# Edge counts by sorted key straight into the adjacency of a graph kernel

**Trace summary.** How to read it: one execution, slowest core, us unless ns; L and a number is a source line. 1 busy time by engine, 2 the same in 40 slices (tenths; PEclk the granted TensorE clock), 3 DMA queues, 4 the chain that set the end, 5 groups by cost and what they waited for, 6 DMA issues and landing times.

```text
span 998.0 us, 15944 instructions
## 1 busy us (share of the span) xinstructions
PE 978.0 (98%) x5726; PEld 792.6 (79%) x5726; DVE 597.3 (60%) x1280; ACT 312.3 (31%) x890; POOL 67.5 (7%) x135
## 2 busy tenths in 40 slices
PE   8999999999999999999899999999999999999998
PEld 6777678999999999986566666666998557988895
DVE  8987899999999999996233238551111111432422
ACT  3444354655565566444101112221111111101101
POOL 2100000000000000123122210000000000000000
PEclk9999999999999999999999999999999999999999
DMA  6000010111111111008582439114001003411002
GB/s 164 2 1 1 1 57 18 36 39 39 43 45 46 48 45 38 14 22 293 167 324 96 152 148 302 56 51 147 1 1 47 1 1 89 113 32 31 16 16 64
DMA packets 40172, 70.00 MB, mean 70 GB/s; under 512 B 21103, under 2 KB 25205, under 8 KB 39602
## 3 DMA queue, kind: packets, MB, share of 16 engines
q1 hardware_dynamic: 37423, 58.81, 18.7%
q0 software_dynamic: 2080, 10.23, 3.0%
q10 hardware_dynamic: 611, 0.20, 0.1%
HBM read 50.10 MB, written 19.12 MB: 69 GB/s over the span
## 4 chain that ended last, share of the span: by engine, by line
PE 89%; DVE 7%; issue 1%; ACT 1%; DMA 1%; POOL 0%; DVEq 0%; SPq 0%; POOLq 0%
PE O L983 19%; PE pw L1161 16%; PE pw L1225 7%; PE pa L1190 7%; PE pc L851 7%; PE O L980 7%; PE ph L1076 5%; PE py L1100 5%; PE pw L1254 4%; PE pa L1237 4%; PE pf L816 2%; DVE ohs_a L1645 2%; PE pt L1149 1%; PE pf L851 1%; DVE ohd L1642 1%
## 5 line engine op out<-in xcount | busy, mean ns | idle before, releaser
L983 PE MATMUL O<-X,masks 125*125 125x260 f32 x1200 | 276.6, 329 | 0.0
L980 PE MATMUL O<-X,CSR 125*125 125x130 f32 x1080 | 244.6, 227 | 0.0
L983 PEld LDWEIGHTS O<-X,masks 125*125 125x125 f32 x1200 | 221.3, 187 | 0.1
L1838 DVE SCALAR_TENSOR_TENSOR masks<-a2b,NA,CSR 125x375 fp32r<-125x375 f32 (+1 forms) x360 | 211.6, 650 | 5.6 <-PE O L983 4.3
L980 PEld LDWEIGHTS O<-X,CSR 125*125 125x125 f32 x1080 | 203.6, 189 | 0.0
L2103 DVE SCALAR_TENSOR_TENSOR UL<-pw,dinv,UH 125x768 fp32r<-125x768 f32 x20 | 20.4, 1018 | 107.7 <-ACT UH L1564 107.7
L1161 PE MATMUL pw<-W 128*125 128x384 f32 x240 | 79.1, 486 | 0.8 <-ACT W L1557 0.8
L851 PE MATMUL pc<-ohs_a,ohd 125*125 125x512 f16 x375 | 77.4, 345 | 0.8 <-DVE ohs_a L1645 0.8
L1161 PE MATMUL pw<-region,xr_or_h 128*125 128x384 f32 x240 | 77.6, 486 | 0.0
L1161 PEld LDWEIGHTS pw<-region,xr_or_h 128*125 128x125 f32 x240 | 45.0, 188 | 32.1
L1645 DVE TENSOR_SCALAR ohs_a<-iota,srcf 125x1250 f16<-125x1250 f16 x128 | 69.6, 544 | 0.0
(11 more groups left out here) (259 smaller groups left out, 1434.4 us busy)
## 6 DMA issues: line engine op xcount, KB each, us to landing
a2b<-a_rows SPq DMA_DIRECT2D x12, 610.4 KB
W<-in_L_ffn_W SPq DMA_DIRECT2D x4, 1152.0 KB, 6.5
WM<-in_L_ffn_W SPq DMA_DIRECT2D x4, 1152.0 KB, 10.2
xr_or_h<-in_x SPq DMA_DIRECT2D x10, 336.0 KB
XH<-in_x SPq DMA_DIRECT2D x12, 280.0 KB
z_rows<-region SPq DMA_DIRECT2D x10, 336.0 KB
region<-y_rows SPq DMA_DIRECT2D x10, 336.0 KB
x_rows<-xr_or_h SPq DMA_DIRECT2D x10, 336.0 KB
```

The costliest lines, as they stand in the source:

```text
L980: nc.tensor.matmul(O[0:P, bank, d - d0, 2 * DP:4 * DP], CSR[:, s, d * P:(d + 1) * P], X[:, buf, s, 4:6, :].rearrange("p k d -> p (k d)"), ...
L983: ins = nc.tensor.matmul(O[0:P, bank, d - d0, 0:4 * DP], kept, X[:, buf, s, 0:4, :].rearrange("p k d -> p (k d)"), start=s == 0, stop=s == ...
L1838: nc.vector.scalar_tensor_tensor(masks[:, s, 0:(d1 - d0) * P], a2b[:, buf, d0 * P:d1 * P], NA1[:, s, bass.ds(h, 1)], CSR[:, s, d0 * P:d1 * ...
```

**Old kernel.**

| | before |
|---|---|
| time, median of 3 | 999.81 us (998.71 to 1001.49) |
| profiled execution, span | 998.0 us |
| TensorE busy | 978.0 us (98%) |
| VectorE busy | 597.3 us (60%) |
| ScalarE busy | 312.3 us (31%) |
| granted TensorE clock | full in all 40 slices |

**Computes.**

```python
src = jnp.concatenate([_s, _d, _loop]); dst = jnp.concatenate([_d, _s, _loop])
_o = jnp.argsort(dst, stable=True); src = src[_o]; dst = dst[_o]
...
x = x + gat(layernorm(x), src, dst, ...)        # 12 heads: softmax over the edges of a node
x = x + routed_ffn(layernorm(x), ...)           # 4 experts, the best one per node
x = x + gcn(layernorm(x), src, dst, ...)        # deg = segment_sum(1, dst); norm = rsqrt(deg)
x = x + ffn(layernorm(x), ...)
```

**Patch.** The edge's key is destination times 10 plus source tile, so it is sorted up to its last digit. A chunk of 125 edges is now counted once, as a product of the one-hot of the source's place within its tile (128 columns, `ohw`) and a one-hot over a window of 416 keys (`ohk`), cut where a bank of 500 keys (50 destinations) ends; four banks are in use in turn. ScalarE copies a full bank to `CSR`, reading it in the other order of its two digits. The degrees come out of head 0: two columns of ones stand beside the rows, so head 0's plain products are 132 columns wide. Slots are 8.5 chunks, and the other work's places in the order move to fit 170 steps.

```diff
-EPT = EC // NT
-PRE, WIN = 2, 21
...
+PERIOD = EC // NT
+CSTEP = 74
+WK = 416
+LEFT = 172
+BD = 50
+BK = BD * NT
+NBK = N // BD
+KRING = 4
...
+def first_key(c):
+    return N * (c // PERIOD) + CSTEP * (c % PERIOD) - LEFT
+
+def key_pieces(c):
+    lo, hi = max(0, first_key(c)), min(NBK * BK, first_key(c) + WK)
+    return [(b, max(lo, b * BK), min(hi, (b + 1) * BK)) for b in range(lo // BK, (hi - 1) // BK + 1)]
...
-        SLOT_START = [(k * WIN + 1) // 2 - PRE for k in range(2 * NT + 2)]
+        SLOT_START = [(17 * k) // 2 for k in range(NT + 2)]
...
-                    for lo, hi in COLS:
-                        ins = nc.tensor.matmul(counts_of(t)[:, lo:hi], ohd[:, n % RING, :], ohs(t * EPT + c)[:, lo:hi],
-                                               start=c == FIRST[t], stop=c == LAST[t])
+                def count(c):
+                    pe.wait_ge(s_oh, c + 1)
+                    for b, lo, hi in key_pieces(c):
+                        if c == FIRST[b] and b >= KRING:
+                            pe.wait_ge(s_blk, b - KRING + 1)
+                        ins = nc.tensor.matmul(pc[:, b % KRING, lo - b * BK:hi - b * BK], ohw[:, c % RING, :],
+                                               ohk[:, c % RING, lo - first_key(c):hi - first_key(c)],
+                                               start=c == FIRST[b], stop=c == LAST[b], skip_group_check=True)
                     ins.then_inc(s_ohf, 1)
...
-                def turn_counts(t, g):
...
-                def turn_last_counts(g):
...
-                    nc.scalar.activation(CD[:, 0:N], counts_of(t)[:, 0:N], ACT.Copy,
-                                         accum_out=deg[:, t:t + 1]).then_inc(s_cd, 1)
...
+                def copy_block(b):
+                    act.wait_ge(s_ohf, LAST[b] + 1)
+                    nc.scalar.copy(CSR[:, :, b * BD:(b + 1) * BD],
+                                   pc[0:P, b % KRING, 0:BK].rearrange("p (n s) -> p s n", s=NT)).then_inc(s_blk, 1)
...
-                    ins = nc.vector.tensor_scalar(ohd[:, n % RING, :], iota[:, t * P:(t + 1) * P],
-                                                  dstf[:, g:g + 1], None, ALU.is_equal)
-                    if not built:
-                        ins = nc.vector.tensor_scalar(ohs(g), iota[:, :], srcf[:, g:g + 1], None, ALU.is_equal)
+                    nc.vector.tensor_scalar(ohw[:, c % RING, :], iota[:, 0:128], within_f[:, c:c + 1], None, ALU.is_equal)
+                    nc.vector.tensor_scalar(ohk[:, c % RING, :], iota[:, 0:WK], keyf[:, c:c + 1], None,
+                                            ALU.is_equal).then_inc(s_oh, 1)
...
+                        if degrees:
+                            nc.scalar.copy(deg[:, d0:d1], O[0:P, bank, 0:d1 - d0, 4 * DP])
```

More of the change, by code:

```diff
@@ L24 @@
 EC = E // P
-EPT = EC // NT
-PRE, WIN = 2, 21
[L27 to L30, removed]
+PERIOD = EC // NT
[6 more added lines that the diff above has]
+KRING = 4
+ROUND = 1.5 * 2.0 ** 23
 ST = 128
@@ L176, in program @@
         edge = ExitStack()
-        srcf = sb(edge, "srcf", [P, ECP])
-        dstf = sb(edge, "dstf", [P, ECP])
+        srcf = sb(edge, "srcf", [P, EC])
+        dstf = sb(edge, "dstf", [P, EC])
         iota = sb(edge, "iota", [P, N], F16)
@@ L183, in program @@
         low = sb(early, "low", [128, NT * 6 * ROOM])
-        ohs_a = sb(early, "ohs_a", [P, 6, N], F16)
-        sb(early, "unused", [128, NT * 6 * ROOM - 6 * N // 2])
+        sb(early, "unused", [128, NT * 6 * ROOM])
         zz = sb(early, "zz", [128, 2 * NT * ROOM + 2 * N])
@@ L190, in program @@
             side = sb(aside, "side", [128, NT * 6 * ROOM])
-        X = sb(heads, "X", [P, 2, NT * 6 * ROOM], F32R)[:, :, 0:NT * 6 * DP].rearrange(
-            "p b (t k d) -> p b t k d", t=NT, k=6)
+        X_rows = sb(heads, "X", [P, 2, NT, 6 * ROOM], F32R)
+        X = X_rows[:, :, :, 0:6 * DP].rearrange("p b t (k d) -> p b t k d", k=6)
         T12 = sb(heads, "T12", [P, 2, NT * ROOM])[:, :, 0:NT * DP].rearrange("p b (t d) -> p b t d", t=NT)
@@ L240, in program @@
         bound = in_low(2250, P, 2 * EC, "p (r c) -> p r c", r=2)
+        start_i = in_low(2980, P, EC).bitcast(I32)
+        startf = in_low(3150, P, EC)
+        tile_f = in_low(3320, P, EC)
         wdup = in_low(2590, DH, 4 * DH, "o (n c d) -> o n c d", n=2, c=2)
@@ L245, in program @@
         ZT_first = zz[:, 2 * D:2 * D + 2 * KF * P].rearrange("p (j k n) -> p j k n", j=2, k=KF)
+        ohw = sb(s1, "ohw", [P, RING, 128], F16)
+        ohk = sb(s1, "ohk", [P, RING, WK], F16)
         WB = sb(s1, "WB", [128, KF, 260])
[L247 to L251, removed]
+        keyf = sb(s1, "keyf", [P, EC])
+        within_f = sb(s1, "within_f", [P, EC])
+        sb(s1, "unused_counts", [P, 824 - 2 * EC])
         ar_first = sb(s1, "ar0", [2 * H, N])
-        outside = sb(s1, "outside", [P, 3])
+        outside = sb(s1, "outside", [P, 2])
         outside1 = sb(s1, "outside1", [P, 1])
         outs = sb(s1, "outs", [1, 1])
-        last_deg = sb(s1, "last_deg", [P, 3])
         most = sb(s1, "most", [P, H])
@@ L261, in program @@
         cd = sb(s1, "cd", [H, H + 1])
-        pc = ps(s1, "pc", [128, 3 * BANK])
-        pct = ps(s1, "pct", [128, BANK])
         pzt = ps(s1, "pzt", [128, BANK])
         pf = ps(s1, "pf", [128, 3, BANK])
+        pc = ps(s1, "pc", [128, KRING, BANK])
+        pct = pc[:, KRING - 1, :]
         s_w, s_e = sem("w_in"), sem("edges_in")
         s_const, s_ident, s_number = sem("constants"), sem("identity"), sem("numbers")
-        s_edge0 = sem("edge_padding")
         s_et, s_ef, s_sd = sem("edge_transposed"), sem("edge_float"), sem("edges_by_lane")
@@ L277, in program @@
         s_oh, s_ohf = sem("onehots"), sem("onehots_used")
[L278 to L283, removed]
-        SLOT_START = [(k * WIN + 1) // 2 - PRE for k in range(2 * NT + 2)]
[L285 to L297, removed]
+        s_blk, s_one = sem("count_blocks_copied"), sem("ones_beside_products")
+        n_const = 5
+        FIRST = [min(c for c in range(EC) if any(x[0] == b for x in key_pieces(c))) for b in range(NBK)]
+        LAST = [max(c for c in range(EC) if any(x[0] == b for x in key_pieces(c))) for b in range(NBK)]
+        SLOT_START = [(17 * k) // 2 for k in range(NT + 2)]
         def slot_of(n):
@@ L306, in node_tile, with blocks_before @@
             return i if 0 <= i < NT else None
[L308 to L314, removed]
+        def blocks_before(d):
+            return -(-d * P // BD)
         def edge_rows(w):
@@ L688, in _ @@
                 nc.gpsimd.iota(iota_i, [[1, N]], base=0, channel_multiplier=0).then_inc(s_number, 1)
+                nc.gpsimd.iota(start_i.rearrange("p (t c) -> p t c", t=NT), [[N, NT], [CSTEP, PERIOD]], base=-LEFT,
+                               channel_multiplier=0).then_inc(s_number, 1)
                 nc.gpsimd.memset(ident[:, :], 0.0).then_inc(s_ident, 1)
@@ L704, in _ @@
                 nc.gpsimd.memset(onesr[:, :], 1.0).then_inc(s_const, 1)
-                for row, lo, hi, node in bounds:
-                    nc.gpsimd.memset(bound[:, row, lo:hi], float(node)).then_inc(s_const, 1)
                 for t in range(3, NT):
                     answer_inverse_sqrt(pool, rstd[:, t:t + 1])
+                pool.wait_ge(s_out, 1)
+                pool.wait_ge(s_v, 1)
+                nc.gpsimd.memset(X_rows[:, 0, :, 6 * DP:6 * ROOM].bitcast(F32), 1.0).then_inc(s_one, 1)
                 def inverse_deviation_of(pool, t):
@@ L872, in bounds_spread @@
                                      start=True, stop=True).then_inc(s_cb, 1)
-                for n, (t, c) in enumerate(STEPS):
+                for n in range(EC):
                     k, at = slot_of(n)
@@ L886, in _ @@
                             turn_z(k - 1, 1)
-                        if at == 5:
+                        if at == 4:
                             project(k - 1, 0)
-                    if n == STEP_OF[SINGLE, FIRST[SINGLE]]:
+                    if n == 96:
                         scores_turned()
-                    if n == 143:
+                    if n == 108:
                         bounds_spread()
-                    if t and c in TURN:
-                        turn_counts(t - 1, TURN[c])
-                    if n == 180:
+                    if n == 150:
                         pe.wait_ge(s_dif, 1)
@@ L898, in _ @@
                         pe.sem_inc(s_mf, NT)
-                    count(t, c)
-                pe.wait_ge(s_ctf, 3 * (NT - 1))
+                    count(n)
+                pe.wait_ge(s_ar, 3)
                 def turn_z(t):
@@ L965, in head @@
                     def head(h, buf, first=False):
+                        plain_end = 4 * DP + 2 * first
                         pe.wait_ge(s_xn, h + 1)
@@ L970, in head @@
                             pe.wait_ge(s_ev, JOBS * h + g + 1)
+                            if first and g == 0:
+                                pe.wait_ge(s_blk, blocks_before(d1))
+                                pe.wait_ge(s_one, 1)
```

(155 more changed lines are left out.)

14 lines of the change are left out of this document (removed).

**Effect.** Run time went down by 4.7%.

| | before | after |
|---|---|---|
| time, median | 999.91 us (4 runs) | 953.90 us (4 runs) |
| ratio to before | | 0.9533 (0.9518 to 0.9549) |
| profiled execution, span | 998.0 us | 950.7 us |
| TensorE busy | 978.0 us | 911.7 us |
| VectorE busy | 597.3 us | 552.3 us |

The kernel is 46.0 us faster. Where that lies is read from three places in the two traces. The first fence is the trace before. Its first row is from the chain of waits (start us, us, engine, tile, line): VectorE takes the extremes of the attention scores (`most`), where the slots have ended. The others are from the timeline (start us, us, engine, line, operation, operands, count): VectorE makes the ten masks of head 0's first group, and TensorE begins with them.

A forecast was written before the change was run, and what follows sets the result against it. TensorE paces the counting stage; relieved, the pace passes to VectorE and the TensorE-ScalarE chain. Ten slots end near 83 us, head 0 follows at 122 us; 166 - 123 = 43 us saved gives 957 us, 8 in 10 between 943 and 973.

The forecast's parts named there:

- The main cause: Counting stage: TensorE set the pace; 206 steps of three products go, 170 chunks of 416 columns replace them.
- its saving from 166 us: Counting stage, the first 166 us or so: shortened to 123 us, so 43 us saved.
- the stretch up to head 0: Behind the slots: 31 us of chunks, 7 us of VectorE's score work and 1 us of waits, ending at 122 us.
- A slot of the node pipeline: Node pipeline: 6.6 us a slot instead of 9.5, paced by VectorE and the chain between TensorE and ScalarE.
- The slots would end near 83 us: Node pipeline: ten slots of 6.6 us end near 83 us.
- 39 us of VectorE's work would follow: Between slots and head 0: 31 us of chunks, 7 us of score work, 1 us of waits.
- 77 chunks of 125 edges behind the slots: VectorE behind the slots: 77 chunks at 0.40 us each, 31 us.
- The compare of 416 columns: VectorE's compare against a key column: an estimated 0.24 us, at 0.26 ns a column; a chunk 0.40 us.
- The forecast's way to a slower kernel: VectorE's key compare runs at a quarter of the rate: 0.82 us a chunk, kernel about 1,025 us; slower 0.03.
- Head 0 would lose about 1 us: Start of head 0: about 1 us lost, since its masks can no longer be made while TensorE finishes counting.
- The heads and all behind them would stay as they were: Heads and everything after: TensorE's work, unchanged in time.
- the ring of four banks: Counting stage: ScalarE's copies read every tenth element and may hold up the four banks; less drastic, no size given.

**Why the forecast of 957 us came near, and which of its steps missed.**

The forecast was 957 us with a range of 943 to 973; measured were 953.9 us, 46.0 us less than before. The main cause is the one it named: TensorE streams 70 thousand columns for the counts instead of 206 x 1250 = 258 thousand. With products that add zeros put in until the columns were 266 thousand again, everything else left as changed, the kernel took 995.1 us: 41 of the 46 us came back. The 9 thousand columns too many are worth about 4 us (0.178 us per 417 columns before), so some 37 us are TensorE's columns alone. The 9 us or so that are left were not parted by a run. The products that turned the counts are gone, and TensorE was busy with them for 9.3 us ahead of head 0 and 1.1 us in it; ScalarE's second reading of the counts is gone too, but with every bank of counts read twice the kernel took 954.3 us, so little of the gain lies there.

The gain needs the narrower compares too, since VectorE is close behind. With the 416-wide compare made twice per chunk, and TensorE kept at full clock by products that add zeros, the kernel took 976.5 us: 22.6 us given back. This and the 37 us sum to more than 46 us because the stage goes at the pace of whichever is slower.

That the total came so near is in part luck: errors on both sides cancelled. The forecast counted its saving from 166 us, where head 0's first product stood at 164.6 us (1.4 us too much), and had the slots end 2.3 us too early; against that it made the stretch up to head 0 about 6.5 us too long, and it left out 1.8 us that the heads gained. The single steps:

**A slot of the node pipeline (the work on one tile of 125 nodes) would take 6.6 us instead of 9.5.** It took 6.77. The mechanism was right: the pace passes to the chain between TensorE and ScalarE, with VectorE behind. When one copy by ScalarE of 0.38 us, made twice per slot, was left out, the slot became 6.00 us long.

**The slots would end near 83 us, and 39 us of VectorE's work would follow.** They ended at 85.3 us, and VectorE's work behind them took 32.7 us. This is the term that was mis-sized. It counted 77 chunks of 125 edges behind the slots; VectorE had worked ahead while the slots waited for ScalarE, since the program puts the extremes of the scores behind its hundredth chunk, and 70 chunks were left, 28 us instead of 31. The other work took 32.7 - 28.0 = 4.7 us and not 8 with its waits. The groups of VectorE instructions in this stretch (count, busy us, mean ns, idle before):

```profile
L1575 DVE TENSOR_SCALAR ohk<-iota,keyf 125x416 f16<-125x416 f16 x70 | 22.2, 317 | 0.0
L1574 DVE TENSOR_SCALAR ohw<-iota,within_f 125x128 f16<-125x128 f16 x70 | 17.0, 243 | 0.2 <-PE pc L808 0.2
```

The mean of one is longer than its step in the chain, since neighbours overlap: 22.2 + 17.0 us for work that took 28 us. The forecast took its costs from steps in the chain, 0.40 us a chunk, and that is what was measured.

**The compare of 416 columns would take 0.24 us.** It took 0.24 us in the chain, against 0.16 us for 128 columns: with steps read to 0.01 us, 0.08 / 288 is about 0.28 ns a column. The forecast's way to a slower kernel, a compare at a quarter of the rate of before (0.26 ns a column), did not occur. The Trainium skill, "VectorE: DVE Perf Modes", section "Side-by-side: where the cycles go for N=2048 bf16", gives four elements a cycle at 0.96 GHz for an operation with one 16-bit source, elements side by side and all data in SBUF, an estimated 0.26 ns an element; the trace agrees within the rounding of the steps.

**Head 0 would lose about 1 us, since its masks could no longer be made while TensorE still counts.** The mechanism held, at about half the size. Before, VectorE began the first mask at 163.13 us, 1.45 us ahead of its product at 164.58 us, and TensorE was still counting. After the change the first mask stands behind the last compare, and TensorE is idle for 0.46 us before its product (the brackets of this timeline row: idle us, and what ended it):

```profile
118.84 0.35 PE L941 MATMUL O<-X,masks 125*125 125x260 f32 x1 [0.46 <-DVE masks L1752]
```

**The heads and all behind them would stay as they were.** This missed by a little: the heads took 275.1 instead of 276.9 us. Ten turning products of the last counts have left head 0, about 1 us of TensorE; whether that is the whole of it was not tried.

**ScalarE's copies, which read every tenth element of a bank, might hold up the ring of four banks in which the counts are summed.** They did not. A copy of 500 elements takes 591 ns, against 579 ns for the 500 elements read in order before, and with every bank read twice the kernel took 954.3 us.

**The granted clock of TensorE stood in no term of the forecast.** It cost the changed kernel little or nothing: with products of zeros put in until the clock stayed whole, it took 952.4 us. But the kernel is near a place where the clock costs much: with the compare made twice and nothing done for TensorE, the kernel took 993.3 us, 17 us more than with TensorE kept at work.

**What to carry to other kernels.**

When the engine that sets the pace is relieved, forecast the stage from the chain that comes next, and take durations from steps in the chain and not from means of overlapping instructions. Count only the work that is still to be done at each point: an engine that waits in one stretch may have made part of the next, as VectorE had here with 7 of 77 chunks. And when the pace passes from TensorE to another engine ahead of a long run of products, look at the granted clock where that run begins: products that add zeros, put into TensorE's waits, gained 17 us in the kernel where the clock had fallen (993.3 to 976.5 us).

**What the runs showed of the hardware.**

With the 416-wide compare made twice and no products added, the granted clock fell to its lower level (0.50, 1.2 GHz) while TensorE waited for VectorE, and it did not come back when the load did. In the execution that was traced, the longest of five, TensorE's record shows it busy without a gap from 145 us on, yet the clock was 0.50 until about 217 us. The heads ran at about half their pace so long, 25 products in 5 us instead of 45: 33 us lost of a span of 1,009.5 us. In the changed kernel the clock fell twice in the same stretch, to a mean of 0.66 over 5 us, and was back at 1.00 in slices where TensorE was busy for 4.0 to 4.1 of 5 us. The Trainium skill, "TensorE: Matmul & The Clock Gate", section "What's actually happening", says that activity releases the throttle; for these 70 us of unbroken activity the trace differs, and the measurement decides. What ended the low clock at 217 us was not found.

The same kernel spreads widely from one execution to the next, from 985.5 us at a mean granted clock of 0.967 to 1,011.3 us at 0.941. With products of zeros in TensorE's waits it stays within 974.9 to 978.0 us.
